# First attention block on 64x64 tiles of TensorE, and its chunks turned in the banks where their features stood

### What does this kernel compute?

```python
x = depthwise_conv3x3(x, k_without_centre) + x          # NHWC, (32, 56, 56, 64), SAME
# attention over the N = 3136 positions of each image, C = 64, 8 features
f, g, h = x @ kernel_f, x @ kernel_g, x @ kernel_h       # (N, 8), (N, 8), (N, 64)
beta = softmax(g @ f.T, axis=-1)                         # (N, N)
out = gamma * (beta @ h) + x
```

### What was edited?

- The first block uses the 64x64 form of scores, weighted values and left tile, as the others do, and so both banks of `turn_ps`. `f_left` and its two copies go. Its output is copied from both banks, summed on GpSimd and checked by an activation of its own, as the others' is.
- Chunks 1 to 6 are turned in the bank of `acc_ps` in which their features stood (chunk 0 still in `turn_ps[:, 1]`, before the first weighted values). The turn waits for the copy of the values from that bank; features of a later chunk in it wait for the copy to `fg`. The queries of the second block are sampled and turned in `acc_ps[:, 1]`, the sample after unit 16 (before: 17) and after 6 chunks (before: 7).
- Chunk 0 is split before its values are copied; the copy now waits for the split.
- The order of the first steps changes on TensorE, ScalarE (9 products of taps before the first exponential, 14 before) and VectorE. The units that were issued in pairs are issued singly.

```diff
-FIRST_SAMPLE, FIRST_TURN = 17, 19
+FIRST_SAMPLE, FIRST_SHIFT, FIRST_TURN, FIRST_QUERIES = 16, 15, 19, 18
-QUARTERS_FROM = 1
 # sample_of, smax_of
-        return self.acc_ps[:, 1, :] if in_quarters(Q - 1) else self.prep_of(0)
+        return self.acc_ps[:, 1, :] if Q else self.prep_of(0)
-        return self.acc_ps[:, 0, FG:FG + 2 * NT] if in_quarters(Q - 1) else self.smax[:, :]
+        return self.acc_ps[:, 0, FG:FG + 2 * NT] if Q >= TURNED_FIRST else self.smax[:, :]
 # TensorE: features, turn_features
                     after(pe, s["stacked"], 2 * (B - 1))
+                    after(pe, s["features_kept"], B - 1)
                 pe.wait_ge(s["stacked"], 2 * (B + 1))
+                if B:
+                    pe.wait_ge(s["h_kept"], B + 1)
 # TensorE: scores (weighted likewise)
-                for i in range(2):
-                    rows = slice(STACK * i, STACK * i + KROWS)
-                    mm = pe.matmul(mem.s_ps[:, u % 2, i, 0:BP], mem.fg[rows, 0, col:col + KT], g[rows, :],
-                                   start=True, stop=True)
+                for k in range(2):
+                    for i in range(2):
+                        rows = slice(STACK * i, STACK * i + KROWS)
+                        mm = pe.matmul(mem.s_ps[KH * k:KH * k + KH, u % 2, i, 0:BP],
+                                       mem.fg[rows, 0, col + KH * k:col + KH * k + KH], g[rows, :],
+                                       start=True, stop=True)
 # TensorE: weighted
+                if u == 0 and first:
+                    pe.wait_ge(s["y_by_act"], 1)
+                    pe.wait_ge(s["features_kept"], 1)
+                    pe.wait_ge(s["queries_kept"], 1)
                 if m == 0 and a:
-                    after(pe, s["o_copied"], a if in_quarters(a) else a - 1)
+                    pe.wait_ge(s["o_copied"], a)
 # TensorE: behind
+                if first and (a, m) == (0, FIRST_SAMPLE):
+                    pe.wait_ge(s["features_kept"], BLOCKS - 1)
+                    sample(1, mem.sample_of(1))
+                elif first and (a, m) == (0, FIRST_TURN):
+                    turn_queries(1, mem.sample_of(1))
 # TensorE: the order
                 features(0, mem.early_made(0))
                 convolve_taps(3)
                 turn_features(0, mem.prep_of(0))
-                convolve_taps(2)
+                features(1, mem.early_made(1))
                 sample(0, mem.prep_of(0))
-                features(1, mem.early_made(1))
+                convolve_taps(1)
                 turn_queries(0, mem.prep_of(0))
                 scores(0)
                 scores(1)
                 convolve_taps(2)
-                pe.wait_ge(s["queries_kept"], 1)
-                turn_features(1, mem.prep_of(0))
                 scores(2)
-                unit(0)
+                weighted(0)
+                turn_features(1, mem.early_made(1))
                 convolve_taps(2)
+                scores(3)
                 unit(1)
-                convolve_taps(3)
+                convolve_taps(2)
                 unit(2)
+                convolve_taps(2)
                 features(2, mem.early_made(2))
                 unit(3)
...
-                    pe.wait_ge(s["features_kept"], c)
-                    turn_features(c, mem.prep_of(0))
+                    turn_features(c, mem.early_made(c))
 # ScalarE: keep_features, keep_values, the order
-                elif c == BLOCKS - 1:
-                    for rows, cols in halves(LEFT):
-                        act.copy(mem.f_left[rows, cols], turned[rows, BP - LEFT:BP]).then_inc(s["left_kept"], 1)
                 act.wait_ge(s["features_done"], B + 1)
+                if B == 0:
+                    act.wait_ge(s["stacked"], 2)
                 products(6)
+                keep_y(0)
+                keep_features(0, mem.prep_of(0))
                 keep_values(0, mem.early_made(0))
-                products(3)
-                keep_y(0)
-                products(1)
-                keep_features(0, mem.prep_of(0))
-                products(1)
                 keep_values(1, mem.early_made(1))
                 products(3)
-                if first and m == CHECK_AT and a and in_quarters(a - 1):
+                if first and m == CHECK_AT and a:
                     check_o(a - 1)
 # VectorE: split, add_up_first, the order
-                    dve.wait_ge(s["h_kept"], B + 1)
+                    if B:
+                        dve.wait_ge(s["h_kept"], B + 1)
+                    if first and m == mine[1]:
+                        dve.wait_ge(s["features_kept"], BLOCKS)
+                        dve.wait_ge(s["queries_kept"], TURNED_FIRST)
                 split(0, mem.early_made(0), range(4))
-                convolve_taps(3)
+                convolve_taps(1)
                 shift(0)
-                convolve_taps(1)
                 keep_queries(0)
                 split(1, mem.early_made(1), range(4))
-                convolve_taps(2)
+                convolve_taps(5)
```

More of the change, by code:

```diff
@@ L93 @@
 PRODUCTS_AT = [3, 6, 9, 12, 15, 18]
-def in_quarters(a):
-    return a >= QUARTERS_FROM
 def steps_at(a):
@@ L233, in __init__ @@
         self.fg = sb("fg", [128, 2, PAIRS * POS], BF16)
-        self.f_left = sb("f_left", [128, 2 * LEFT], BF16)
         self.f_sample = sb("f_sample", [128, PAIRS, 2 * SAMPLE], BF16)
@@ L391, in attention @@
                        "blocks_set stack_set consts_set diag_set conv_dve conv_pe conv_pool products late_products y_by_act features_done "
-                       "parts rest stacked turned features_kept left_kept sample_kept h_kept "
+                       "parts rest stacked turned features_kept sample_kept h_kept "
                        "sampled max_read shifted g_turned queries_kept queries_sent features_sent scores_done exp_done pv_done dve_sums pool_sums o_copied den_done "
@@ L592, in scores @@
                         pe.wait_ge(*features_ready(s, q * BLOCKS + chunk_of(m)))
-                        if m == FULL and not in_quarters(a):
-                            pe.wait_ge(s["left_kept"], 2)
                 after(pe, s["exp_done"], u - 1)
@@ L601, in scores @@
                 col = q * POS + m * KT
-                if m == FULL and in_quarters(a):
+                if m == FULL:
                     for i in range(2):
@@ L608, in scores @@
                     return
[L609 to L614, removed]
-                        for i in range(2):
-                            rows = slice(STACK * i, STACK * i + KROWS)
-                            mm = pe.matmul(mem.s_ps[KH * k:KH * k + KH, u % 2, i, 0:BP],
-                                           mem.fg[rows, 0, col + KH * k:col + KH * k + KH], g[rows, :],
-                                           start=True, stop=True)
[L620 to L623, removed]
-                    mm = pe.matmul(mem.s_ps[:, u % 2, i, 0:BP], mem.fg[rows, 0, col:col + KT], g[rows, :],
-                                   start=True, stop=True)
+                for k in range(2):
[4 more added lines that the diff above has]
+                                       start=True, stop=True)
                 mm.then_inc(s["scores_done"], 1)
@@ L644, in weighted @@
                 if m == FULL:
[L645 to L662, removed]
+                    for i in range(2):
+                        own = slice(CH * i, CH * i + CH)
+                        mm = pe.matmul(mem.turn_ps[own, i, 0:BP], mem.h[own, q, m, own], mem.p_left[own, :],
+                                       start=False, stop=True)
                     mm.then_inc(s["pv_done"], 1)
                     return
[L665 to L668, removed]
+                for k in range(2):
+                    keys = slice(KH * k, KH * k + KH)
+                    for i in range(2):
+                        ch = slice(CH * i, CH * i + CH)
+                        mm = pe.matmul(mem.turn_ps[ch, k, 0:BP], mem.h[keys, q, m, ch],
+                                       mem.p[keys, (a * FULL + m) % SLOTS, i, :],
+                                       start=(m == 0), stop=(k != i and m == FULL - 1))
                 mm.then_inc(s["pv_done"], 1)
@@ L684, in unit @@
             def unit(u):
-                a, m = divmod(u, UNITS)
                 weighted(u)
[L687 to L713, removed]
+                scores(u + 3)
+                behind(u)
             def ahead(u):
@@ L729, in behind @@
                 a, m = divmod(u, UNITS)
-                if prepared_in(a) is not None and query_in(a) is not None and step_at(a, "sample", m):
+                if first and (a, m) == (0, FIRST_SAMPLE):
[3 more added lines that the diff above has]
+                    turn_queries(1, mem.sample_of(1))
+                elif prepared_in(a) is not None and query_in(a) is not None and step_at(a, "sample", m):
                     sample_next(a)
@@ L789, in _ @@
                     scores(u)
[L790 to L794, removed]
+            made = done + 2
```

(40 more changed lines are left out.)

### What does the profiler show before the change?

One profiled execution on the slowest core, in us unless ns is written; L12 is line 12 of the kernel. 1 busy time (PEld: TensorE's weight loads), 2 busy tenths in 40 slices (PEclk: granted clock), 3 DMA queues, 4 the chain that ended last, 5 costly groups with the idle time before them and its releaser, 6 DMA issues.

```text
span 436.4 us, 11189 instructions; the slowest of 8 cores (434.2 to 436.4 us)
## 1 busy us (share of the span) xinstructions
PE 402.0 (92%) x4295; PEld 171.6 (39%) x4295; DVE 374.3 (86%) x483; ACT 386.5 (89%) x525; POOL 347.9 (80%) x238
## 2 busy tenths in 40 slices
PE   9698999898999999989999999999999999999990
PEld 4444432433334334343443444343444444343440
DVE  5755898999869999999999997989999898998783
ACT  4878866897999999989989899999999999999982
POOL 3988957699698998989989779685958868585871
PEclk9989999999999999999999999999999999999996
DMA  7400000011021021110211111111010111110100
GB/s 180 155 2 2 2 0 2 5 31 48 3 54 26 2 56 27 35 46 4 55 27 33 46 26 35 27 33 26 27 32 5 33 27 33 27 35 25 26 23 26
DMA packets 35418, 14.22 MB, mean 33 GB/s; under 512 B 30624, under 2 KB 35104, under 8 KB 35232
## 3 DMA queue, kind: packets, MB, share of 16 engines
q1 hardware_dynamic: 35360, 13.46, 13.1%
HBM read 6.92 MB, written 3.54 MB: 24 GB/s over the span
## 4 chain that ended last, share of the span: by engine, by line
PE 50%; DVE 19%; ACT 17%; issue 9%; POOL 2%; DMA 1%; SPq 1%; DVEq 0%; ACTq 0%; POOLq 0%
PE turn_ps L660 32%; DVE acc_ps L1145 10%; ACT p L828 9%; PE s_ps L617 9%; PE acc_ps L538 2%; ACT tap_out L860 2%; DVE acc_ps L1116 2%; PE acc_ps L519 2%; DVE total L1145 2%; DMA x<-in_x 1%; ACT o L841 1%; ACT acc_odd L850 1%; PE turn_ps L667 1%; PE turn_ps L648 1%; DVE stack L1015 1%
## 5 line engine op out<-in xcount | busy, mean ns | idle before, releaser
L828 ACT ACTIVATE p<-s_ps 128x896 f32<-128x896 f32 x336 | 297.6, 940 | 9.6 <-PE s_ps L624 3.3
L660 PE MATMUL turn_ps<-p,h 64*64 64x448 f32 x2496 | 290.2, 538 | 1.8 <-ACT o L841 1.8
L1145 DVE TENSOR_TENSOR acc_ps<-acc_ps,p 128x896 f32<-128x896 f32 x174 | 191.4, 1100 | 28.0 <-ACT p L828 14.0
L1288 POOL TENSOR_TENSOR acc_pool<-acc_pool,p 128x896 f32<-128x896 f32 x75 | 159.6, 2128 | 19.4 <-ACT p L828 17.0
L617 PE MATMUL s_ps<-fg 51*64 51x448 bf16 x1248 | 122.2, 355 | 2.0 <-ACT p L828 1.4
L660 PEld LDWEIGHTS turn_ps<-p,h 64*64 64x64 f32 x2496 | 92.5, 134 | 65.9 <-issue 42.6
L1273 POOL TENSOR_TENSOR y<-y,tap_out 128x448 f32<-128x448 f32 x70 | 90.4, 1291 | 4.9 <-ACT tap_out L860 0.5
L617 PEld LDWEIGHTS s_ps<-fg 51*64 51x64 bf16 x1248 | 36.1, 104 | 108.4 <-ACT p L828 94.7
L1288 POOL TENSOR_TENSOR acc_pool<-p 128x896 f32<-128x896 f32 x14 | 29.7, 2122 | 43.2 <-ACT p L828 43.2
L1145 DVE TENSOR_TENSOR acc_ps<-p 128x896 f32<-128x896 f32 x13 | 30.8, 2366 | 1.9 <-DVE stack L1052 1.4
L869 ACT ACTIVATE tap_out<-x,taps 128x448 f32<-128x448 f32 x36 | 26.1, 724 | 0.0
(11 more groups left out here) (111 smaller groups left out, 294.5 us busy)
## 6 DMA issues: line engine op xcount, KB each, us to landing
rden<-rden_hop SPq DMA_DIRECT2D x26, 112.0 KB, 3.0
out<-out_block SPq DMA_DIRECT2D x13, 224.0 KB, 2.2
x<-in_x SPq DMA_DIRECT2D x1, 1682.0 KB, 11.5
x<-in_x SPq DMA_DIRECT2D x6, 232.0 KB, 6.2
fg<-stack SPq DMA_TRANSPOSE x52, 2.4
den_terms<-left_hop SPq DMA_DIRECT2D x26, 3.5 KB, 2.3
x<-in_x SPq DMA_DIRECT2D x1, 290.0 KB, 3.3
out<-out_block SPq DMA_DIRECT2D x2, 112.0 KB, 1.7
```

Source lines behind the costliest of these rows:

```text
L660: mm = pe.matmul(mem.turn_ps[ch, k, 0:BP], mem.h[keys, q, m, ch], mem.p[keys, (a * FULL + m) % SLOTS, i, :], start=(m == 0), stop=(k != i ...
L828: act.activation(mem.p[:, n % SLOTS, :, :], mem.s_ps[:, u % 2, :, 0:BP], ACT.Exp)\
L1145: dve.tensor_tensor(to, before, tile, ALU.add).then_inc(s["dve_sums"], 1)
L1288: pool.tensor_tensor(mem.acc_pool[:, :, :], before, tile, ALU.add).then_inc(s["pool_sums"], 1)
```

### What were the times without the change?

| | |
|---|---|
| time, median of 3 runs | 438.36 us (438.29 to 438.75) |
| profiled execution: time, span of the slowest core | 438.41 us, 436.4 us |
| spans of the 8 cores | 434.2 to 436.4 us |
| busy: PE, ACT, DVE, POOL | 402.0, 386.5, 374.3, 347.9 us |
| first 84 us, busy: PE, DVE, POOL, ACT | 73.24, 63.41, 61.12, 60.80 us |
| 138 to 164 us, busy: ACT, PE, POOL, DVE | 25.09, 24.38, 24.32, 24.04 us |

### What did the forecast say?

The prediction took GpSimd and VectorE to close the first block, with ScalarE almost full in the second. It summed 438.4 - 2.8 (earlier first block) + 1.0 (ScalarE's added work) = 436.6 us, range 434.0 to 438.6.

### Faster or slower?

The kernel now needs 4.3% more time.

| | before | after |
|---|---|---|
| time, median of 8 runs each, same chip | 438.31 us (438.15 to 439.35) | 457.32 us (456.50 to 459.71) |
| ratio, of two of the eight runs | | 1.0428, 95% interval 1.0407 to 1.0448 |
| profiled execution, span of the slowest core | 436.4 us | 452.9 us |
| its other cores | 434.2 us and up | six cores 436.5 to 439.5 us, one more 452.9 us |

The change made the kernel 19 us slower. Runs in which one die is slower than the other are left out of a ratio, which leaves two of the eight here; but every one of the eight had slowed cores and none of the eight of the kernel before, so all count in the median, and the ratio of the medians is 1.0434.

What follows compares the result with a forecast made beforehand.

Steps and rivals of the forecast that it cites:

- 2.8 us earlier for the end of the first block: First block's end: 2.8 us earlier, about 2 us through the front and the splits, the rest by cheaper units.
- GpSimd's wait of 3.92 us: First block: GpSimd idle 3.92 us until a tile's exponential came, so its first add can start at most 3.9 us earlier.
- VectorE is also nearly full in front of its last split: First block, before the last split at 61.92 us: VectorE has little idle time and does not speed up by itself.
- The tiles' gain of 5.8 us: First block on TensorE: 24 full tiles 0.24 us cheaper each, 5.8 us in all, not all of it on the path.
- a wait of 1.94 us: First block's end: TensorE had waited 1.94 us for the finished sum, so GpSimd and VectorE close the block.
- From the second block on nothing changes: Second block to the end: no gain or loss counted beyond the terms already in the sum.
- Some 1 us: ScalarE, almost full in the second block: its added output check (0.95 us) and copies leave some 1 us of extra time.
- The way to the other side: First block: 9 products instead of 14, GpSimd's convolution and adds 2 us later, plus ScalarE's work: 439.8 us; slower had chance 0.10.

### Why was the prediction wrong?

The prediction gave 436.6 us (434.0 to 438.6) for a kernel of 438.4 us; measured were 457.3 us, and 444.2 us on another chip. The main cause is TensorE's clock: with the cheaper tiles and the new order of the first block TensorE waited 3.8 us instead of 1.1 to 1.9 us between the first two blocks, the granted clock fell to 1.2 GHz on all cores at that place, and after it had climbed back some pairs of cores were granted 0.81 for about 160 us. With five matmuls of ones put into that wait and nothing else changed, the kernel took 440.1 us; on the same chip in the same session a kernel with the wait left open, and its five warm-up matmuls cut into ten short ones, took 455.8 us.

The 19 us come apart so, with the runs without the stretch, on another chip, as the step between: 13.1 us for the stretch at 0.81 (457.3 less 444.2), and 5.6 us that are there without it (444.2 against 438.55 us). Of these, 2.4 us lie outside the spans of the cores: the time less the slowest core's span was about 4.4 us in place of 2.0 us. The other 3.2 us are in the slowest core (439.7 in place of 436.5 us), and the clock shows in them twice. First, from the start of the second block to the end a core without the stretch took 358.4 to 359.8 us, and with the wait filled 357.1 to 357.5 us: the drop in the wait cost 0.9 to 2.7 us. Second, five of the traced cores, on four of which the clock had already fallen at 63.4 to 67.9 us and on one at 20.5 to 23.9 us, started the second block at 80.5 to 81.4 us and not at 77.1 to 78.7 us, and these are the slowest cores. In the kernel before a drop at that place delayed nothing (77.5 to 78.0 us). In the kernel after the last additions of exponentials wait for the second block's queries, because both use the same bank; on such a core the queries were copied at 74.03 us, on one without that drop at 70.11 us. This is read from the rows; no run puts the order of the queries back by itself.

- **"2.8 us earlier for the end of the first block", about 2 us of it through the front and the splits: the step that failed in the sum.** On core 3, whose clock did not fall before 60 us in either kernel, it came 0.15 us earlier (77.40 against 77.55 us); the median over eight cores went from 77.84 to 77.96 us. The first half of the step was right: the first exponential came at 18.96 in place of 21.44 us. But the prediction had only part of that lost again, and all of it was: the convolved data of chunk 2 were copied at 31.34 in place of 31.47 us, and the later splits kept about that distance. In between, the chain of waits, which had run on TensorE alone, went through ScalarE for almost 3 us (the copy of chunk 1's features, two products of the convolution, an exponential). That is a reading of the chain; no run changes this order. The prediction's rows were of a core whose clock had been at 0.50 from 22.2 to 25.6 us and whose chunks 2 to 4 were 2 us late for that, and GpSimd's wait of 3.92 us on it, taken as the room for an earlier start, was 1.56 us on core 3.
- **"VectorE is also nearly full in front of its last split": right, and it holds back whoever comes early.** An addition of exponentials takes 1.08 us while GpSimd rests and up to 2.02 us while GpSimd works. In the kernel before, a core that split chunk 4 at 48.00 us had the last split at 61.92 us, and one that split it at 45.89 us had it at 61.44 us: of 2.1 us, 0.5 us were left. The Trainium skill ("SBUF — State Buffer", "SBUF: two separate sides") states that the port pair shared by VectorE and GpSimd is where engines contend, for operations of VectorE with two SBUF inputs, and that one fully blocks the other; the trace agrees that these two-input additions suffer, and shows 0.94 us more, for 1.08 us alone.
- **The tiles' gain of 5.8 us "not all on the path": right, and none of it was.** Units took 0.94 us instead of 1.19 us, and the saving turned into waits. With the full tiles of the first block put back to the old form and the new order kept, the block ended no later on cores without a drop, and TensorE waited 2.4 us instead of 3.8 us. The prediction had a wait of 1.94 us in front of it and read it as a sign of who ends the block. It did not ask what a TensorE that is done 2 us sooner does meanwhile.
- **"From the second block on nothing changes": the step that failed in the result.** The first matmuls of the second block took 2.23 us instead of 1.22 us, at 1.2 GHz, and the stretch at 0.81 followed on some cores. The kernel before shows the same drop to 1.2 GHz in other places (on four cores at 105.7 to 111.0 us, behind waits of about 1.9 us), and this was in the trace when the range was given. The range had no room for the clock at all. The Trainium skill ("TensorE: Matmul & The Clock Gate", "Seeing it yourself") states a third clock of 13/16, by a peak-current limiter, for a whole die and as long as the load lasts. The granted 0.81 agrees with 13/16; that it took cores in pairs and ended near 250 us, with TensorE busy before and behind, does not, and here the measurement decides.
- **"Some 1 us" for ScalarE's added work: not refuted, and not shown to be ScalarE's.** With the wait filled the median core ended 0.1 us ahead of the kernel before's, but half of the cores of the kernel before lose time by their drop at 105.7 to 111.0 us. Cores without a drop from the start of the second block to 427 us compare so, from that start to the end: 356.5 to 356.7 us before, 357.1 to 357.5 us with the wait filled, and 356.6 to 356.9 us with the old tiles, where ScalarE has the same added work.
- **The way to the other side, GpSimd running dry for lack of products: it did not happen.** Its convolution ended at 59.45 in place of 59.56 us on core 3. The 439.8 us for it did not follow from its own terms either: 2 us and 1 us on 438.4 us are 441.4 us. The slower result came another way.

So the change with the wait filled gains nothing that these runs can tell on the median core, and its slowest core is still later: 440.1 us against 438.2 us.

Open: whether the stretch comes only behind the denser first block. The kernel before with a wait of 3.9 us had the drop in both traced runs and no stretch in any of eight (440.7 and 441.5 us), but in those sessions kernels with the denser block were free of it too or weren't run. Open too is what changes with time: one chip gave the stretch in six of six runs and some minutes later in none of six.

### What carries over to other kernels?

An engine that is made faster off the critical path waits longer at the next join. When this engine is TensorE, look at the wait, not only at who ends last: here some 2 us more of waiting cost 0.9 to 2.7 us on a core through the clock, and 15 us where a stretch at 0.81 followed, and five matmuls of ones in the wait took both away. A gain at the front of a long stage has to be followed along the chain to the next milestones: here 2.5 us at the first exponential were 0.1 us when chunk 2 was convolved. And compare cores whose clock fell at the same places: a drop of 3.4 us in the first block moved the chunks of a core by 2 us, which is as much as the change was hoped to give.

### What did the runs show of the hardware that was not expected?

- A granted clock of 0.81 that begins 4 to 6.5 us after TensorE is back at 1.00, lasts about 163 us (on eight traced cores from 87.3 to 87.9 us to 250.0 to 250.6 us), always takes both cores of a pair, and ends while the load goes on. It came in 14 of 14 runs in two sessions (35 of 56 pairs) and in none of 10 runs of such kernels in two others, one of them on the same chip (there in one run a whole die had a mean clock of 0.81 to 0.82).
- The same drop to 1.2 GHz, beginning at 63 to 65 us, went with a second block 2 to 4 us later on all eight traced cores that had it in the new order of the work, and with no delay on the four that had it in the kernel before.
- 2.4 us of time outside all cores' spans, present in 12 of 12 runs of one program and gone in all 12 when its five warm-up matmuls became ten of half the width.
